# Gathering only the columns that a core's own rows use, in a two-step graph product on eight cores

### What is the reference?

```python
def layernorm(x): return (x - mean(x, -1)) / sqrt(var(x, -1) + 1e-5)
h = maximum(layernorm(x), 0)                        # x: 5120 x 64, adj: 5120 x 5120
u = par_u[0] * par_u[1] * (diag_u[:, None] * h[:2048] @ W_u) + h[:2048]
i = par_i[0] * par_i[1] * (diag_i[:, None] * h[2048:] @ W_i) + h[2048:]
e = concatenate([u, i])
g = adj @ (adj.T @ e)
x = x + layernorm(g) * gamma + beta + h
# then a second network on maximum(layernorm(x), 0), with adj as its graph H:
#   edge_scores = softmax(cos * H, axis=1); an edge is kept only if its score is >= about 0.000244
#   a row without kept edges gives zero; the network's output is added to x

w = (1 + arange(5120)) ** -0.5;  w = w / w.mean()   # how adj is drawn
p = clip(0.000390625 * w[:, None] * w[None, :], 0, 1)
adj = (uniform(5120, 5120) < p) * uniform(5120, 5120, 0.05, 0.02)
```

### What was edited?

Each core now works in three steps.

1. It loads only its own 640 rows, column by column (5120 x 640 entries), in nine pieces, and ScalarE sums the absolute values of each of the 5120 columns (`sizes`), 128 columns to an operation, while `e` is made as before.
2. VectorE and TensorE make a list of the columns with a sum above zero (`listed`, `list_columns`): a running count in each partition, the offsets of the partitions by a product with a triangle of ones, and the list itself by 40 small products of marked positions.
3. GpSimd gathers the listed columns by indirect DMA (`gpsimd_gathers`), 32 columns to a tile: each column lies in a table as four quarters of 1280 entries, so that a tile has 128 rows of 5 KB, one to a partition. There are 36 tiles in 7 groups (room for 1152 columns) and 18 buffers. An index of an empty place of the list is out of bounds, and nothing is moved for it. VectorE turns each tile in 32x32 squares (`turn`), and TensorE multiplies it by `e` in 40 blocks (`edges`). `fold_edges`, `read_edge` and `row_products` follow for each group; the last takes the untransposed tile as it came.

A core whose list has more than 1152 columns takes the general path. Rows and columns are dealt to the cores in turn (row n to core n mod 8) rather than in runs, on the host. The host also lays out the table of quarters for each core. TensorE no longer turns the own rows. The sums of the columns are marks only, and the greatest entry is taken from the gathered tiles.

The core of the diff (removed functions are those shown above: `turn_own`, `products`, `turn_edge`, the old `row_products` and `tensor_units`, with their counterparts on the other engines):

```diff
+WIDE = 32
+QUADS = P // WIDE
+QUARTER = N // QUADS
+OWN_QUARTER = OWN // QUADS
+TILES = 36
+ROOM = WIDE * TILES
+GROUPS = (6, 6, 6, 6, 6, 4, 2)
+GROUP_AT = tuple(sum(GROUPS[:n]) for n in range(len(GROUPS) + 1))
+DEEP = max(GROUPS)
+RAW = 3 * DEEP
+PIECES = (5, 5, 5, 5, 5, 5, 5, 3, 2)
+PIECE_AT = tuple(sum(PIECES[:n]) for n in range(len(PIECES) + 1))
...
+        self.own_v = i["own_columns"].rearrange("(p b) r -> p b r", b=NB)
+        self.table = i["column_quarters"]
...
+        raw_at = m.take(4 * NB * OWN)
+        self.own_columns = m.at("own_columns_in", raw_at, [P, NB, OWN])
+        self.raw = m.at("own_raw", raw_at, [P, RAW, QUARTER])
+        turned_at = [m.take(4 * NB * DEEP * WIDE) for _ in range(2)]
+        self.turned = [m.at(f"own_turned{r}", turned_at[r], [P, NB, DEEP * WIDE]) for r in range(2)]
+        self.by_row = m.at("own_by_row", turned_at[0], [P, NB, WIDE])
+        self.by_tile = m.at("own_by_tile", turned_at[0] + 4 * NB * WIDE, [P, NB, TILES])
+        self.weighed = m.at("own_weighed", turned_at[1], [P, NB, WIDE])
...
+        for n, size in enumerate(PIECES):
+            b = slice(PIECE_AT[n], PIECE_AT[n] + size)
+            sp.dma_start(o.own_columns[:, b, :], o.own_v[:, b, :]).then_inc(piece_loaded[n], 16)
...
+    def gpsimd_gathers(pool):
+        pool.wait_ge(index_ready, 1)
+        for t in range(TILES):
+            if t >= RAW:
+                pool.wait_ge(rows_done, group_of(t - RAW) + 1)
+                pool.wait_ge(greatest_done, group_of(t - RAW) + 1)
+            nc.gpsimd.indirect_dma_start(
+                out=o.raw[:, t % RAW, :], out_offset=None, in_=o.table,
+                in_offset=bass.IndirectOffsetOnAxis(ap=o.index[:, t:t + 1], axis=0),
+                bounds_check=QUADS * N - 1, oob_is_err=False).then_inc(gathered[t % RAW], 16)
...
+    def sizes(act, n):
+        act.wait_ge(piece_loaded[n], 16)
+        for b in range(PIECE_AT[n], PIECE_AT[n + 1]):
+            nc.scalar.activation(o.own_columns[:, b, :], o.own_columns[:, b, :], ACT.Abs, accum_out=o.size[:, b:b + 1]).then_inc(size_ready, 1)
+    def copy_edge(act, g):
+        act.wait_ge(edges_done, g + 1)
+        at_least(act, folded, g - 1)
+        n = GROUPS[g]
+        acc = k.bank(EDGE_BANKS[g % 2], n * WIDE).rearrange("p (t c) -> p t c", c=WIDE)
+        nc.scalar.activation(o.wide[g % 2][:, 0:n, :, :], acc.unsqueeze(2).to_broadcast([P, n, QUADS, WIDE]), ACT.Copy)\
+          .then_inc(wide_out, 1)
...
+        for n in range(len(PIECES)):
+            if n < PARTS:
+                copy_h(act, n)
+                if 1 <= n < PARTS - 1:
+                    root(act, n + 1)
+            sizes(act, n)
+        for g in range(len(GROUPS)):
+            copy_edge(act, g)
+        for q in (2, 3):
+            copy_rows(act, lambda out, rows: nc.scalar.activation(out, rows, ACT.Copy), q)
...
+        def listed():
+            dve.wait_ge(size_ready, NB)
+            dve.wait_ge(constants, constants_made)
+            link(nc.vector.tensor_scalar(o.held[:], o.size[:], 0.0, None, ALU.not_equal))
+            nc.vector.tensor_tensor_scan(o.count[:], o.ones[:], o.held[:], 0.0, ALU.mult, ALU.add).then_inc(count_ready, 1)
+            link(nc.vector.tensor_tensor(o.value[:], o.held[:], o.code[:], ALU.mult))
+            dve.wait_ge(offset_ready, 1)
+            dve.wait_ge(count_ready, 1)
+            link(nc.vector.tensor_scalar(o.place[:], o.count[:], k.bank(OFFSET_BANK, 1), -1.0, ALU.add, ALU.add))
+            link(nc.vector.tensor_scalar(o.low[:], o.place[:], WIDE - 1, None, ALU.bitwise_and))
+            link(nc.vector.tensor_scalar(o.high[:], o.place[:], WIDE.bit_length() - 1, None, ALU.arith_shift_right))
+            for h in range(2):
+                b = slice(h * HALF_MARKS, (h + 1) * HALF_MARKS)
+                shape = [P, HALF_MARKS, WIDE]
+                link(nc.vector.tensor_tensor(o.by_row[:, b, :], o.low[:, b].unsqueeze(2).to_broadcast(shape),
+                                             o.row_of[:].unsqueeze(1).to_broadcast(shape), ALU.is_equal))
+                nc.vector.tensor_tensor(o.weighed[:, b, :], o.by_row[:, b, :],
+                                        o.value[:, b].unsqueeze(2).to_broadcast(shape), ALU.mult).then_inc(marks_ready, 1)
+                shape = [P, HALF_MARKS, TILES]
+                nc.vector.tensor_tensor(o.by_tile[:, b, :], o.high[:, b].unsqueeze(2).to_broadcast(shape),
+                                        o.tile_of[:].unsqueeze(1).to_broadcast(shape), ALU.is_equal).then_inc(marks_ready, 1)
+            nc.vector.tensor_scalar(o.greatest[:, len(GROUPS):], k.bank(OFFSET_BANK, 1, 1), float(ROOM), 1.0e3,
+                                    ALU.is_gt, ALU.mult).then_inc(greatest_done, 1)
+            dve.wait_ge(list_summed, 1)
+            nc.vector.tensor_copy(o.parts_of_list[:], k.bank(LIST_BANK, TILES)).then_inc(list_out, 1)
+            dve.wait_ge(list_ready, 1)
+            whole = k.bank(WHOLE_LIST_BANK, TILES)
+            nc.vector.tensor_scalar(o.index[:], whole, -float(QUADS), o.first_row[:], ALU.mult, ALU.add).then_inc(index_ready, 1)
+            link(nc.vector.tensor_scalar(o.valid[:], whole, 0.0, None, ALU.is_gt))
+        def turn(t):
+            g = group_of(t)
+            dve.wait_ge(gathered[t % RAW], 16 * (t // RAW + 1))
+            at_least(dve, edges_done, g - 1)
+            cols = slice((t - GROUP_AT[g]) * WIDE, (t - GROUP_AT[g] + 1) * WIDE)
+            nc.vector.transpose(o.turned[g % 2][:, :, cols], o.raw[:, t % RAW, :].rearrange("p (k a) -> p k a", a=WIDE))\
+              .then_inc(tile_turned, 1)
+        def greatest(g):
+            first = GROUP_AT[g] % RAW
+            nc.vector.tensor_reduce(o.greatest[:, g:g + 1], o.raw[:, first:first + GROUPS[g], 0:OWN_QUARTER], AX.XY, ALU.max,
+                                    apply_absolute_value=True).then_inc(greatest_done, 1)
+        def read_edge(g):
+            n = GROUPS[g]
+            dve.wait_ge(folded, g + 1)
+            at_least(dve, rows_done, g - 1)
+            valid = o.valid[:, GROUP_AT[g]:GROUP_AT[g + 1]].unsqueeze(2).to_broadcast([P, n, D])
+            nc.vector.tensor_tensor(o.edge[g % 2][:, 0:n, :], k.bank(FOLD_BANKS[g % 2], n * D).rearrange("p (t d) -> p t d", d=D),
+                                    valid, ALU.mult).then_inc(edge_read, 1)
...
+        listed()
+        for g in range(len(GROUPS)):
+            for t in tiles(g):
+                turn(t)
+                if g > 0 and t == min(GROUP_AT[g] + 2, GROUP_AT[g + 1] - 1):
+                    read_edge(g - 1)
+            greatest(g)
         flag()
-        for panel in range(LATE, LAST):
-            read_edge(dve, panel)
-        dve.wait_ge(own_copied, groups_before(len(PANELS)))
+        read_edge(len(GROUPS) - 1)
+        flag_out()
...
+    def list_columns(pe):
+        pe.wait_ge(count_ready, 1)
+        nc.tensor.matmul(k.bank(OFFSET_BANK, 1), o.before[:], o.count[:, NB - 1:NB], start=True, stop=True)
+        nc.tensor.matmul(k.bank(OFFSET_BANK, 1, 1), o.all[:], o.count[:, NB - 1:NB], start=True, stop=True)\
+          .then_inc(offset_ready, 1)
+        for b in range(NB):
+            if b % HALF_MARKS == 0:
+                pe.wait_ge(marks_ready, 2 * (b // HALF_MARKS) + 2)
+            done = nc.tensor.matmul(k.bank(LIST_BANK, TILES, rows=quad(b % QUADS)), o.weighed[:, b, :], o.by_tile[:, b, :],
+                                    start=b < QUADS, stop=True, skip_group_check=True)
+        done.then_inc(list_summed, 1)
+        pe.wait_ge(list_out, 1)
+        nc.tensor.matmul(k.bank(WHOLE_LIST_BANK, TILES), o.repeat[:], o.parts_of_list[:], start=True, stop=True)\
+          .then_inc(list_ready, 1)
+    def edges(pe, g):
+        pe.wait_ge(tile_turned, GROUP_AT[g + 1])
+        at_least(pe, wide_out, g - 1)
+        n = GROUPS[g]
+        for b in range(NB):
+            done = nc.tensor.matmul(k.bank(EDGE_BANKS[g % 2], n * WIDE, rows=half(b)), o.emb[:, b, :],
+                                    o.turned[g % 2][:, b, 0:n * WIDE], start=b < 2, stop=True, skip_group_check=True)
+        done.then_inc(edges_done, 1)
+    def fold_edges(pe, g):
+        pe.wait_ge(wide_out, g + 1)
+        at_least(pe, edge_read, g - 1)
+        for n in range(GROUPS[g]):
+            part = o.wide[g % 2][:, n, :, :].rearrange("p q c -> p (q c)")
+            done = nc.tensor.matmul(k.bank(FOLD_BANKS[g % 2], D, n * D), part, o.centre[:], start=True, stop=True)
+        done.then_inc(folded, 1)
+    def row_products(pe, g):
+        pe.wait_ge(edge_read, g + 1)
+        for t in tiles(g):
+            for q in range(QUADS):
+                done = nc.tensor.matmul(k.bank(ROW_BANKS[q], OWN_QUARTER, rows=half(t)), o.edge[g % 2][quad(q), t - GROUP_AT[g], :],
+                                        o.raw[quad(q), t % RAW, 0:OWN_QUARTER], start=t < 2, stop=True, skip_group_check=True)
+        done.then_inc(rows_done, 1)
+    def tensor_stream(pe):
+        pe.wait_ge(constants, constants_made)
```

(144 more changed lines are left out.)

214 lines of the change are left out of this document (78 added, 136 removed).

### What did one profiled run look like?

The page is one execution under the profiler, slowest core; times in us unless marked ns, Lnnn a source line. Parts: engine busy times, 40 slices in busy tenths (PEclk is TensorE's granted clock), DMA queues, the critical chain, the costliest instruction groups (busy, mean ns, idle before and its releaser), DMA issues.

```text
span 335.7 us, 3360 instructions; the slowest of 8 cores (333.5 to 335.7 us)
## 1 busy us (share of the span) xinstructions
PE 271.2 (81%) x1431; PEld 128.0 (38%) x1431; DVE 73.8 (22%) x146; ACT 43.2 (13%) x98; POOL 5.5 (2%) x21
## 2 busy tenths in 40 slices
PE   0259999898899875859996685999769598999993
PEld 0144445343534221244332222633222145546673
DVE  0652666745107000000330000006000001600003
ACT  1033111210510000034000001600000044000002
POOL 2000000000000000000000000000000000000003
PEclk9997999997999998969999979799979799999998
DMA  7999999999999999999999999999999999999940
GB/s 176 306 335 325 341 343 322 339 310 350 329 327 337 336 337 322 339 342 329 339 327 344 347 344 332 329 349 320 347 334 333 320 347 333 332 330 335 339 171 23
DMA packets 8657, 106.73 MB, mean 318 GB/s; under 512 B 960, under 2 KB 1088, under 8 KB 3264
## 3 DMA queue, kind: packets, MB, share of 16 engines
q1 hardware_dynamic: 8496, 106.33, 95.2%
q10 hardware_dynamic: 144, 0.16, 0.1%
HBM read 106.32 MB, written 0.16 MB: 317 GB/s over the span
## 4 chain that ended last, share of the span: by engine, by line
PE 48%; DMA 41%; DVE 5%; ACT 4%; issue 1%; POOL 1%; POOLq 0%; DVEq 0%; ACTq 0%; SPq 0%
DMA own_ring<-slab 38%; PE ps L1944 34%; PE ps L1931 7%; PE ps L1921 3%; ACT own_turned L1740 3%; DMA own_x_and_small<-x_and_small 3%; PE ps L1972 1%; PE ps L1958 1%; DVE own_h L1827 1%; DVE own_emb L1829 1%; POOL own_h_inv L1728 1%; ACT own_wide L1748 0%; PE ps L1912 0%; PE ps L1961 0%; PE ps L1985 0%
## 5 line engine op out<-in xcount | busy, mean ns | idle before, releaser
L1944 PE MATMUL ps<-own_ring,own_emb 128*64 128x512 f32 (+1 forms) x880 | 194.7, 582 | 30.7 <-DMA own_ring<-slab 25.3
L1944 PEld LDWEIGHTS ps<-own_ring,own_emb 128*64 128x64 f32 x880 | 67.4, 141 | 136.8 <-issue 91.8
L1931 PE MATMUL ps<-own_ident,own_ring 128*128 128x128 f32 x200 | 34.6, 325 | 27.8 <-DMA own_ring<-slab 20.1
L1797 DVE COPY own_edge<-ps 128x512 f32<-128x512 f32 (+2 forms) x7 | 3.8, 540 | 200.0 <-PE ps L1958 174.9
L1931 PEld LDWEIGHTS ps<-own_ident,own_ring 128*128 128x128 f32 x200 | 25.8, 163 | 40.0 <-issue 16.8
L1740 ACT ACTIVATE own_turned<-ps 128x512 f32<-128x512 f32 (+1 forms) x55 | 28.8, 558 | 28.6 <-PE ps L1931 28.3
L1748 ACT ACTIVATE own_wide<-ps 128x512 f32<-128x512 f32 (+1 forms) x7 | 3.8, 538 | 201.3 <-PE ps L1944 201.3
L1849 DVE TENSOR_REDUCE own_greatest<-own_turned 128x1 f32<-128x5120 f32 x5 | 27.4, 5479 | 5.4 <-ACT own_turned L1740 5.4
L1972 PE MATMUL ps<-own_turned,own_edge 128*64 128x320 f32 x152 | 26.5, 434 | 0.0
L1972 PEld LDWEIGHTS ps<-own_turned,own_edge 128*64 128x64 f32 x152 | 12.8, 137 | 12.6 <-issue 8.4
L1921 PEld LDWEIGHTS ps<-own_x_and_small,own_h_t 64*128 64x128 f32 x80 | 9.5, 187 | 6.8 <-issue 6.8
(11 more groups left out here) (49 smaller groups left out, 51.0 us busy)
## 6 DMA issues: line engine op xcount, KB each, us to landing
own_ring<-slab SPq DMA_DIRECT2D x31, 2560.0 KB, 31.1
own_ring<-slab SPq DMA_DIRECT2D x8, 1280.0 KB, 31.9
own_ring<-slab SPq DMA_DIRECT2D x15, 640.0 KB, 27.8
own_ring<-slab SPq DMA_DIRECT2D x1, 1536.0 KB, 16.5
own_x_and_small<-x_and_small SPq DMA_DIRECT2D x1, 1430.0 KB, 9.7
own_ring<-slab SPq DMA_DIRECT2D x1, 1024.0 KB, 11.8
own_ring<-slab SPq DMA_DIRECT2D x1, 384.0 KB, 23.3
own_ring<-slab SPq DMA_DIRECT2D x1, 256.0 KB, 19.5
```

The lines of the kernel that those rows point to most:

```text
L1931: done = nc.tensor.transpose(k.bank(TURN_BANKS[n % 2], P, m * P), tile(u)[:, at, c:c + P], o.ident[:])
L1944: done = nc.tensor.matmul(k.bank(PANEL_BANK[panel], cols, rows=slice(D * half, D * half + D)), o.emb[:, b, :], tile(u)[:, at, q * cols:(q ...
```

### How fast was the old version?

| | before |
|---|---|
| time, median of 3 runs (range) | 330.86 us (330.82 to 331.39) |
| span of the profiled execution, slowest core | 335.7 us |
| spans of all 8 cores | 333.5 to 335.7 us |
| TensorE busy | 271.2 us, 81% |
| VectorE busy | 73.8 us, 22% |
| ScalarE busy | 43.2 us, 13% |
| GpSimd busy | 5.5 us, 2% |
| moved by the DMA engines | 106.73 MB, 318 GB/s in the mean |

### What did the forecast say?

DMA bounds the kernel before; after the change, TensorE was to bound the groups. Start to 88 us, plus 102 of TensorE's work makes 190, plus 8.4 for the end is 198 of span, less 5: 194 us, range 170 to 222.

### What happened to the run time?

Run time went down by 40.1%.

The changed kernel takes 198.49 us in the median of 4 runs (197.74 to 199.29), against 331.06 us for the kernel before. The ratio is 0.5994 (95% interval 0.5975 to 0.6012). The time lies in the predicted range of 170 to 222 us, 4.5 us above the predicted 194. The profiled execution took 198.82 us, with a span of 197.1 us on its slowest core (core 5) and 194.0 us on its fastest.

The account below looks back on a forecast made before the run.

Parts of the forecast that it names:

- the sum: Whole kernel: loading, column sums, list and first gathers to 88 us, TensorE's 102 to 190, end to 198, less 5: 194.
- The start: Before the groups: loads done at 48 us, ScalarE's sums near 61, list at 72, first gathers and last turn at 88.
- a core's list: Listed columns per core: about 1280 entries in 640 rows fall in 1000 to 1100 different columns, some 22 MB.
- From there TensorE bounds: Groups after 88 us: TensorE needs 102 us, 15 a group, above VectorE's about 10 and the gathers' 12.
- waits for ScalarE's copies: In the groups: TensorE's waits for ScalarE's copy make 7 us of the 102.
- Row products: TensorE in the groups: 288 at 0.1 us, scaled from 0.17 us for 320 columns, 29 us.
- The products' total: Edges matmuls on TensorE: 7 x 40 x 2 of 192 columns at about 0.10 us make 56 us.
- The end: After the last products: 8.4 us as in the kernel before, bringing the span from 190 to 198 us.
- The profiler's share: Span to measured time: 5 us taken off the span of 198 us for the profiler, giving 194.

### Why the prediction of 194 us held, and which of its steps did not

**The main cause** is that the change cuts both the bytes and TensorE's work. The kernel before was bound by its loads: 106.7 MB at 334 GB/s is 320 us. The change moves 35.5 MB. Fewer bytes alone are worth only a part: the kernel before, cut to 33.5 MB with all its work kept, took 293.0 us, with TensorE busy for 260 of 292 us. The rest of the way to 198.5 us comes from the work that goes with the bytes: no own rows are turned on TensorE and 36 tiles of 32 columns are multiplied instead of 5120 columns, so that TensorE is busy for 104 us instead of 271. Both had to fall, as the sum had it. That fewer bytes alone are not enough is measured; that less work alone would not be is argued from DMA engines that were busy to the end.

**The start was right, with two misses that offset each other in part.** I put a core's list at 1000 to 1100 columns, and the gathered bytes give 1001 to 1100. I put the end of the loading and of ScalarE's column sums at 61 us, the list at 11 us more, and the first products at 88 us. Measured: the list began at 60.5 us, was there at 69.9 us, and the first products began at 90.7 us. So the list took 9.4 us instead of 11, and the step from it to the products 20.8 us instead of 16: 5.2 us from the first gather's issue to its turn, 12.9 more to the sixth, and 1.5 for the last turn. VectorE's part of `e` ended at 60.4 us, within 0.1 us of ScalarE's last sum, after a wait of 3.9 us for TensorE, which itself had waited for a copy of ScalarE. TensorE ran there at 1.2 GHz by its pace: the same weight loads took 326 ns in the mean and before 187, and the first change of the clock on record is a rise at 95.4 us. It waited anyway for the others. Before, then after:

```profile
L1921 PEld LDWEIGHTS ps<-own_x_and_small,own_h_t 64*128 64x128 f32 x80 | 9.5, 187 | 6.8 <-issue 6.8
```

```profile
L1941 PEld LDWEIGHTS ps<-own_x_and_small,own_h_t 64*128 64x128 f32 x80 | 17.6, 326 | 14.4 <-ACT own_h_t L1722 10.9
```

**"From there TensorE bounds" was wrong.** For the groups I added up 102 us of TensorE's work, 15 us a full group, with VectorE at 10 and the gathers at 12 us hidden behind it. The stretch took 93.7 us, but TensorE was busy for only some 70 of it. Another 17.3 us are waits for VectorE's turns, for which the sum had nothing, and 5.7 us are waits for ScalarE's copies, for which it had 7. TensorE alternated with VectorE, and a full group started 16.8 us after the one before: VectorE reads the folded edges of one group in the middle of its turns of the next, and so holds three turns back until the fold is done. With that read moved behind the turns the kernel took 190.6 us instead of 198.5. With all gathered bytes taken away the groups still started 16.8 us apart. I compared the engines' totals and did not follow the order of VectorE's queue in the diff.

**Row products were oversized by a factor of four.** I scaled 0.17 us for 320 columns to 0.1 us for 160, and had 29 us. They took 7 us, 23 ns each in a row of 48. Part of the difference is their order, in which neighbours use other 32 rows of TensorE. With all tiles of one quarter in a row, 48 took 2.04 us at full clock instead of 1.09 us. The rest of the difference is open. The Trainium skill, "TensorE: Matmul & The Clock Gate", "Part 3: Packing small matmuls — row/col tiling", says that matmuls on different row groups overlap and gives 3.07 times for four of them at 512 columns. The factor of 1.9 measured here agrees in kind.

**The products' total was right for two opposite reasons.** I had 56 us for them at 0.10 us each, and measured 54.4 us. At 2.4 GHz 80 matmuls of 192 columns take 6.72 us, 84 ns each. In the changed kernel the same 80 take 9.5 us, since the clock falls in the wait before them (on core 5 at 122.7 us, ahead of products that start at 123.95), and the first part runs at 1.2 GHz; the last two groups, narrower, took 4.6 and 2.6 us. I had no term for the clock. Core 5 of the changed kernel, TensorE alone (busy, count, clock, DMA share, GB/s):

```profile
93.00:95.00 2.00, 2.00 (x16) 1.00 0.97 338
126.00:128.00 2.00, 2.00 (x16) 0.50 1.07 294
130.00:132.00 2.00, 2.00 (x28) 1.00 0.99 317
```

16 matmuls in 2 us at 0.50, which is 1.2 GHz, 28 at 1.00. With the wait filled by 28 idle products, cores 0 to 3 kept 2.4 GHz in most groups and came to 185.6 to 190.7 us, though the kernel's time stayed at 199.8 us, as cores 4 to 7 stuttered. The same page of the Trainium skill, "HAM oscillation — how this bites in real kernels", says that waits for data between bursts throttle TensorE again, so that each burst starts slow; the trace agrees, here with VectorE's turns as the wait.

**The end was short.** I took 8.4 us from the last products to the end, as before; it is 12.7 us. From the issue of the store to the end of the span it is 8.2 us (188.93 to 197.1), before 2.7 us (332.95 to 335.7). In the trace's records GpSimd's drain at the end of its block lasts 4.9 us instead of 1.0 and keeps the other engines for 2.3 us after the store is issued, and SyncE's last branch comes 4.0 us after the one ahead of it instead of 0.6. The drain is as long, 4.9 us, where the 36 gathers are issued but move nothing, so it does not come from their bytes. That it comes from their issue is likely, but was not tried, and why the branch comes late is open.

**The profiler's share was wrong.** I took 5 us off the span (198 less 5 is 193, not 194), the difference between one span of 335.7 us and the times of other executions. An execution's own time is 1.7 us above its longest span here (198.82 and 197.1), and in seven executions of the kernel before 1.7 to 1.9 us above it (331.25 and 329.5 in one). So the 198 us of span that I predicted and the 197.1 us measured agree by more luck than 194 and 198.5 us show: the groups came out 8 us short, the end 4 us long, the first products 3 us late. And the groups came so near only because two errors offset each other: 22 us too much for the row products, and nothing for 17 us of waits for VectorE.

### What carries over to other kernels?

When a load-bound kernel is cut to what is needed, the new bound can be no engine's total but the order of one engine's queue, as here. Follow one round of the loop and ask of each in-order instruction what it waits for and which later ones stand behind it; here one call, placed three turns later, was worth 4%. Reckon a wait of some microseconds ahead of a burst of matmuls at more than its length, since the burst can then start at half the clock: here the 80 products behind a wait of 3.8 us took 9.5 us instead of 6.7. And ask what is behind the bound that you lift: here gathers that start late for want of free buffers. The trace of the changed kernel hints at it: GpSimd stands there for 46.6 us in three waits for row products, which cost nothing while VectorE's order was the bound.

### What was not expected of the hardware?

- The clock row can show full clock where TensorE runs at half: 16 matmuls in 2 us both at 93 us (recorded 1.00) and at 126 us (0.50). The first change on record on that core is a rise at 95.4 us. The pace of equal instructions tells it.
- The four cores of one die stuttered together. Besides the kernel with idle products in the wait, all of cores 4 to 7 started their first products within 1.3 us of each other (81.4 to 82.7 us) in the two kernels without gathered bytes, and the first 80 products took 16.9 to 19.6 us there, but 8.1 to 9.5 us on cores 0 to 3, which started as closely. Short stretches of it stand in the kernel with the read moved, too (core 7: 66 products in 5.7 us, then five bursts of 1 to 6). The cause is open.
- GpSimd issues a gather of 128 rows of 5 KB every 1.26 us. The first was landed and being turned 5.2 us after its issue (70.85 to 76.09 us), and the stream ran at 332 GB/s with 5 KB rows, as fast as the loads with their longer ones.
